# Later steps behind the norms, and a pace of 1.05, in the side programs of a fused fourth layer

### What is the reference?

```python
def layer_norm(x, g, b):
    mu = jnp.mean(x, axis=-1, keepdims=True)
    var = jnp.mean(jnp.square(x - mu), axis=-1, keepdims=True)
    return (x - mu) * jax.lax.rsqrt(var + EPS) * g + b

def global_mha(x, in_w, in_b, out_w, out_b, nh):        # 8 heads of 16, over all 1024 tokens
    scores = jnp.einsum('bqhd,bkhd->bhqk', q, k) / np.sqrt(hd)
    attn = jax.nn.softmax(scores, axis=-1)
    o = jnp.einsum('bhqk,bkhd->bqhd', attn, v).reshape(Bq, Sq, D)
    return o @ out_w.T + out_b

def local_mha(x, in_w, in_b, out_w, out_b, nh):         # 4 heads, a window of 5 tokens
    ...
# then: both attentions side by side, a two-layer fusion with its residual, a norm,
# a two-layer feed-forward with its residual, a norm, the addition to the tokens,
# and from the sum the next layer's norm and its x @ W_gat
```

### Which lines change?

It changes at which half-step pieces of the side programs stand, and nothing of what they compute. In `pre`, everything behind the normalising comes two half-steps (before the pace factor) later on all engines, and `local` begins at half-step 31 instead of 28. In `tail`, the factor goes from 1.1 to 1.05, which holds for `tally` too. The pieces of `tail` up to VectorE's first norm keep their numbers; GpSimd's first root keeps 52, while ScalarE's normalising goes from 54 to 57 and everything that follows from it by 3. ScalarE's second normalising goes from 89 to 94 (VectorE's statistics from 84 to 87), its third from 104 to 113 (statistics from 99 to 105). The loads of the next image's stacks are issued two steps later.

```diff
--- before.py
+++ after.py
...
-    LOADS, LOAD_AFTER = 12, 8
+    LOADS, LOAD_AFTER = 12, 10
...
-    LOCAL_START = 28
-    PRE_PACE, LOCAL_PACE, TAIL_PACE = 1.25, 1.42, 1.1
+    LOCAL_START = 31
+    PRE_PACE, LOCAL_PACE, TAIL_PACE = 1.25, 1.42, 1.05
...
-                yield 7 + 2 * u
+                yield 9 + 2 * u
...
-                yield 11 + 2 * i
+                yield 13 + 2 * i
...
-                yield 19 + 2 * u
+                yield 21 + 2 * u
...
-                yield 56 + 2 * u
+                yield 59 + 2 * u
...
-            yield from two_layers(b, 62, 10, [xc], lambda half, j: k.t_ffn1 + half, k.t_ffn2,
+            yield from two_layers(b, 65, 10, [xc], lambda half, j: k.t_ffn1 + half, k.t_ffn2,
...
-                yield 106 + 2 * u
+                yield 115 + 2 * u
...
-            yield 111
+            yield 120
...
-                yield 8 + 2 * u
+                yield 10 + 2 * u
...
-                yield 12 + 2 * i
+                yield 14 + 2 * i
...
-                    yield 15
+                    yield 17
...
-            yield 19
+            yield 21
...
-                yield 20 + 2 * u
+                yield 22 + 2 * u
...
-            yield 26
+            yield 28
...
-            yield 30
+            yield 32
...
-            yield from normalise(f.x2, f.xn[:, b % 3], f.norm["tail"], norm_ready, b, 1, 54, normed)
+            yield from normalise(f.x2, f.xn[:, b % 3], f.norm["tail"], norm_ready, b, 1, 57, normed)
...
-                yield 57 + 2 * u
+                yield 60 + 2 * u
...
-            yield from bend(b, 63, 10, 6)
-            yield from normalise(f.x2, f.xn[:, b % 3], f.norm["tail"], norm_ready, b, 2, 89, normed)
-            yield from normalise(f.x2, k.t_tm[:, b], f.norm["tail"], norm_ready, b, 3, 104, normed)
+            yield from bend(b, 66, 10, 6)
+            yield from normalise(f.x2, f.xn[:, b % 3], f.norm["tail"], norm_ready, b, 2, 94, normed)
+            yield from normalise(f.x2, k.t_tm[:, b], f.norm["tail"], norm_ready, b, 3, 113, normed)
...
-                yield 107 + 2 * u
+                yield 116 + 2 * u
...
-            yield 112
+            yield 121
...
-            yield from unbend(b, 65, 10)
-            yield from add_residual(b, 80, 14, residual_ready, 2)
-            yield from norm(chain_tail, f.xn[:, b % 3], "tail", 84, moments)
-            yield 98
+            yield from unbend(b, 68, 10)
+            yield from add_residual(b, 83, 14, residual_ready, 2)
+            yield from norm(chain_tail, f.xn[:, b % 3], "tail", 87, moments)
+            yield 104
...
-            yield from norm(chain_tail, k.t_tm[:, b], "tail", 99, moments)
+            yield from norm(chain_tail, k.t_tm[:, b], "tail", 105, moments)
...
-                yield 16 if j == 0 else 27
+                yield 18 if j == 0 else 29
...
-                yield 20 if j == 0 else 31
+                yield 22 if j == 0 else 33
...
-            yield 55
+            yield 58
...
-            yield 58
+            yield 61
...
-            yield 87
+            yield 90
...
-            yield 90
+            yield 96
...
-            yield 94
+            yield 100
...
-            yield 102
+            yield 108
...
-                yield 24 if j == 0 else 36
+                yield 26 if j == 0 else 38
...
-            yield 113
+            yield 122
...

```

### What does the profiler show before the change?

One profiled execution on the slowest core, in us unless ns is written; L12 is line 12 of the kernel. 1 busy time (PEld: TensorE's weight loads), 2 busy tenths in 40 slices (PEclk: granted clock), 3 DMA queues, 4 the chain that ended last, 5 costly groups with the idle time before them and its releaser, 6 DMA issues. The chain is left out here.

```text
span 2378.0 us, 27128 instructions
## 1 busy us (share of the span) xinstructions
PE 1904.3 (80%) x9143; PEld 901.3 (38%) x9143; DVE 1575.2 (66%) x3665; ACT 1041.1 (44%) x1735; POOL 705.8 (30%) x679
## 2 busy tenths in 40 slices
PE   4986886798599766779986888887888986997994
PEld 3323422332242233546653222322332222785663
DVE  5687777778786875554745576566566664563887
ACT  1433241233304215535541766666755765123664
POOL 5203600630171041014442212313224124025760
PEclk7988998889799877879996999989997998756997
DMA  5003000300130001021002101101100100003210
GB/s 158 0 22 87 26 2 26 79 26 21 34 71 1 21 8 27 1 89 37 1 17 80 43 19 40 43 16 34 52 17 27 29 3 8 11 1 112 10 9 36
DMA packets 54677, 79.88 MB, mean 34 GB/s; under 512 B 16865, under 2 KB 27735, under 8 KB 54304
## 3 DMA queue, kind: packets, MB, share of 16 engines
q1 hardware_dynamic: 46898, 69.84, 9.7%
q10 hardware_dynamic: 4334, 7.29, 1.5%
q0 software_dynamic: 3328, 1.28, 1.1%
HBM read 49.84 MB, written 24.68 MB: 31 GB/s over the span
## 5 line engine op out<-in xcount | busy, mean ns | idle before, releaser
L2519 DVE TENSOR_REDUCE f_half_max<-f_ring 128x1 f32<-128x512 f32 x512 | 334.1, 684 | 272.9 <-PE f_ring L2182 272.1
L2402 ACT ACTIVATE f_probs<-f_ST 128x512 f32<-128x512 f32 x512 | 292.8, 597 | 209.3 <-PE f_ST L2209 205.2
L2182 PE MATMUL f_ring<-f_stacks 96*128 96x512 bf16 x512 | 207.3, 405 | 52.1 <-DVE f_half_max L2519 24.9
L822 DVE TENSOR_REDUCE att_half_max<-att_ring 128x1 f32<-128x512 f32 x256 | 162.5, 684 | 85.2 <-PE att_ring L704 83.8
L2209 PE MATMUL f_ST<-f_stacks 99*128 99x512 bf16 x512 | 203.3, 402 | 11.7 <-ACT f_probs L2402 11.7
L805 ACT ACTIVATE att_probs<-att_ST 128x1024 f32<-128x1024 f32 x128 | 129.3, 1023 | 154.4 <-PE att_ST L729 154.2
L2226 PE MATMUL f_O<-f_probs,f_v_ext 128*32 128x512 f32 x1024 | 152.9, 673 | 0.1
L2182 PEld LDWEIGHTS f_ring<-f_stacks 96*128 96x128 bf16 x512 | 50.6, 99 | 247.0 <-DVE f_half_max L2519 147.0
L747 PE MATMUL att_O<-att_probs,v_ext 128*64 128x512 f32 x512 | 134.2, 651 | 6.5 <-DVE att_den L841 6.5
L1317 DVE TENSOR_TENSOR loc_weighed<-loc_wide,l_pad 128x512 f32<-128x512 f32 x200 | 124.6, 683 | 17.6 <-PE loc_wide L1271 12.9
L729 PE MATMUL att_ST<-stacks 96*128 96x512 bf16 (+1 forms) x512 | 136.3, 394 | 0.0
(11 more groups left out here) (599 smaller groups left out, 3688.0 us busy)
## 6 DMA issues: line engine op xcount, KB each, us to landing
f_stacks<-f_parts SPq DMA_DIRECT2D x192, 64.0 KB, 2.3
parts_dram<-l_parts SPq DMA_DIRECT2D x8, 768.0 KB, 3.6
stacks<-parts_dram SPq DMA_DIRECT2D x24, 256.0 KB, 9.7
stacks<-parts_dram ACTq DMA_DIRECT2D x24, 256.0 KB, 10.5
f_parts<-f_parts SPq DMA_DIRECT2D x8, 768.0 KB, 3.6
es_raw<-L_ffn_edge_index SPq DMA_DIRECT2D x8, 512.0 KB, 5.2
bm_mix<-mix SPq DMA_DIRECT2D x8, 512.0 KB, 9.6
xn_cm<-x SPq DMA_DIRECT2D x4, 512.0 KB, 5.9
```

The lines of the kernel that those rows point to most:

```text
L822: nc.vector.tensor_reduce(half_max[:, h % 2, t, n:n + 1], ring[:, i % RING], AX.X, ALU.max, negate=True).then_inc(reduced, 1)
L2182: nc.tensor.matmul(ring[:, i % RING], f.stacks[0:STACK, 0, at, t * P:(t + 1) * P], f.stacks[0:STACK, 1, at, n * BANK:(n + 1) * BANK], star ...
L2402: nc.scalar.activation(f.probs[:, s % PROBS, n * BANK:(n + 1) * BANK], ST[:, i % HALVES], ACT.Exp).then_inc(probs_ready, 1)
L2519: nc.vector.tensor_reduce(f.half_max[:, h % 2, t, n:n + 1], ring[:, i % RING], AX.X, ALU.max, negate=True).then_inc(reduced, 1)
```

### How long did it take before?

| what | value |
|---|---|
| time, median of three runs | 2381.57 us |
| the profiled execution: its time, its span | 2380.62 us, 2378.0 us |
| granted TensorE clock over the span | 0.876 of full speed |
| busy: PE, PE weight load, DVE, ACT, POOL | 80%, 38%, 66%, 44%, 30% |
| the stream of 256 steps in the trace | 1296 to 2012 us |
| PE busy in the stream's stretches 1440:1632, 1632:1826, 1826:2012 | 156.88, 162.68, 156.28 us |
| ACT busy in the same stretches | 119.75, 120.59, 120.61 us |
| last tail with the tally beside it | 2012 to about 2162 us |

### Did it help?

The kernel now needs 0.6% less time.

The changed kernel takes 2370.05 us (median of eight runs, 2360.46 to 2374.7) against 2381.51 us before (eight runs): a ratio of 0.994, with a 95% interval of 0.9916 to 0.9964. A second set of runs of it gave 0.9953 (0.9935 to 0.9971).

What follows compares the result with a forecast made beforehand. TensorE, executing in order, sets the pace of the 256-step stream. Of its 17.4 us of waits 14 us were counted as won, less 3 us after the last step: -11 us, 2370.5 us, range 2362 to 2379.

Steps and rivals of the forecast that it cites:

- The main cause: Tails and next images' first norms: wider distances remove nearly all of TensorE's waits for normed tiles, 11.1 + 6.3 us.
- The rival: Tails: the closer spacing of the pieces, or the new order as such, makes the gain; no chance given.
- The closing part: After the last step: three units more of tally precede the last tail's transposes, costing 2 to 3 us.
- The sum: Whole kernel: 14 us won in the stream, 3 us lost after the last step, -11 us together.
- The gain: Stream: 17.4 us of TensorE's waits on the path, counted as 14 us after some return as other waits.
- The give-back: Stream: some of the 17.4 us returns as other waits, since engines catch up and tail pieces stand closer; 14 us remain.
- The other side: Tails: transposes two half-steps behind normalising still wait, only 6.3 us won; about 2390 us, chance of slower 0.09.
- Its other fear: In the slower case, denser tails cost 10 us, beside 5 us for the closing part.

Runs made afterwards that it cites:

- the first norms' part alone: The kernel before with only pre's later steps, local from 31 and loads two steps later; tail and pace as before: 2363.09 us, ratio 0.9949.
- a cure of three further collisions: The whole change at pace 1.1 with the old numbers in the last tail, plus three GpSimd waits for VectorE's split: 2350.93 us, ratio 0.9882.
- a version (ratio 0.9836 to 0.9863): The whole change at pace 1.1: ratio 0.9863 to the kernel before; with the old numbers in the last tail too: 0.9836.

### Why was the prediction right, and where its sum was wrong?

**The main cause.** The prediction was that the change removes waits behind the norms: GpSimd's root begins when VectorE has published a norm's statistics and takes 3.8 us, ScalarE's normalising stood two half-steps (2.8 us) behind it, and TensorE, in order, waited for the normed tiles. That is what happened. TensorE's waits at those transposes went from 11.1 to 1.9 us in the tails and from 6.3 us to none in the next images' first norms; ScalarE's waits for the root in the tails went from 25.8 to 0.3 us. (At the first norms ScalarE had waited only 0.8 us for the root; there TensorE stood too close behind ScalarE's normalising, as the prediction had it.) The stream became 10.8 us shorter (715.8 to 705.0), nearly all of it idle time of TensorE, and the kernel 11.5 us faster (2381.51 to 2370.05). With a root twice as long the kernel before takes 2439 us and the changed one 2405 us: the two moved another 22 us or so apart, as a gap that holds a wait must make them.

**The rival.** The closer spacing of the tail was not the cause: the pace of 1.05 alone gave 2387.8 us against 2382.05 (ratio 1.0019, 0.9999 to 1.0039). That the new order as such won something beside the distance is not excluded: the tail's new numbers at the old pace gave 2358.14 us against 2382.05, 24 us less, more than the 11.1 us of waits that were counted in the tails.

**The closing part.** Two to three microseconds were forecast as the cost of putting three more units of the tally ahead of the last tail; the closing part grew by 3.7 us, and TensorE's idle time in it by 3 us (17.0 to 20.1). With the old numbers in the last tail, and the old pace there and in the tally, that idle time was 17.0 us again.

**The step that was mis-sized.** The sum took 17.4 us of waits, let 3.4 us of them come back as other waits, and counted 14. Both terms were far too small and their errors nearly cancelled: that the forecast of 2370.5 us lies half a microsecond from the measured time is luck. The gain: the first norms' part alone made the kernel 15 us faster by the medians (ratio 0.9949, 0.993 to 0.9967), where the waits counted there are worth 4 to 6; in its profile the waits for row maxima fell by 5.7 us and those for the pads by 3.0 us along with the 6.3 us that was counted. The whole change without the new pace gave 2342.41 us against 2374.24, 32 us. The give-back: the same change with the pace of 1.05 gave 11 to 12 us, so some 20 us came back, not 3.4.

**Where they came back.** The changed kernel joins the closer pace with a later start of `local`, the windowed attention's side program. Together they put GpSimd's first root of a tail ahead of local's fourth product instead of behind it; with the pace alone, or the later start alone, it stays behind. When the root ends, two wide products run one after the other on GpSimd, for 4.65 us, just when VectorE splits a head's row maxima. VectorE's operations of 0.17 us then last 2.34 and 2.28 us, and TensorE waits 4.54 us for row maxima, once per tail. With the fourth product held until the split was done (and one addition moved, which left the longest wait that it was aimed at, 4.0 us, at 3.8) the kernel took 2349.64 us against 2374.24. By the ratios that is 11 to 14 us of the 20, while TensorE's waits for row maxima fell from 31.5 to 18.1 us and its idle time in the stream and the closing part from 126.7 to 116.5 us.

The rest of the give-back isn't settled. In the run with the pace alone TensorE's waits were no longer than before (107.6 against 109.7 us by the sum of its rows in the stream), but its busy time in the stream was 615.0 us at a mean granted clock of 0.91 where it was 598.65 us at 0.93; over all runs of that set the clock was 0.871 on the mean, against 0.876 for the kernel before. Why that order of work got the lower clock no run here shows, and it does not carry over to the whole change, whose runs had 0.877 and 0.878 on the mean at pace 1.05 and 0.879 at 1.1.

**The other side.** The forecast of the slower case feared that the transposes, now two half-steps behind the normalising instead of three, go on waiting; they waited 1.9 us in all. Its other fear, that denser tails cost 10 us, came nearer than the main sum did: the pace took back some 20. The danger lay in a pair of engines that the forecast did not look at: GpSimd against VectorE.

### What carries over to other kernels?

A reader placed after a helper by a count of steps waits as soon as the helper's chain is longer than those steps: compare the chain's time in the timeline with the step's length, and put the reader behind it. After every such move look at the new longest wait of the engine that sets the pace, for one collision took back 11 to 14 us here; and an in-order queue that is made to wait holds everything behind it, which turned a cure of three further collisions into a loss of 8 us. Change distance and pace in separate runs: their sum hid a version (ratio 0.9836 to 0.9863) well ahead of the one that was made.

### What did the runs show of the hardware?

A tiny VectorE operation on tiles in SBUF that starts while a wide GpSimd operation runs ends with it in these traces: 2.34 us for a subtraction of 128x8, 2.28 us for a cast of 128x8, beside GpSimd products of 2.3 us each. It met operations on two tiles in SBUF and casts, but not the row maxima, which read PSUM (685 ns on the mean before and after), nor VectorE's products of a PSUM bank with a tile in SBUF (683 and 680 ns). The Trainium skill, page "SBUF — State Buffer", section "Who interferes with whom", says that VectorE and GpSimd share one pair of ports as an exclusive lock for the whole instruction, which concerns VectorE's operations with two inputs in SBUF and, where they run in a two-port mode, its casts, and not its reductions. The traces here agree: the operations held are of these kinds, and each ends with GpSimd's.

The same kernel's time follows the granted clock from run to run: the whole change at pace 1.1 ran in 2336.07 us at a mean clock of 0.882 and in 2350.39 us at 0.875. Two single executions of one kernel can thus differ by 14 us, and a smaller difference between two single profiles is no evidence by itself.
